# Perceiver block, one core: inputs stored in the order in which they are read, ctx given in both orientations

**Profile.** How to read it: one execution, slowest core, us unless ns; L and a number is a source line. 1 busy time by engine, 2 the same in 40 slices (tenths; PEclk the granted TensorE clock), 3 DMA queues, 4 the chain that set the end, 5 groups by cost and what they waited for, 6 DMA issues and landing times.

```text
span 371.5 us, 7208 instructions
## 1 busy us (share of the span) xinstructions
PE 358.7 (97%) x2492; PEld 316.9 (85%) x2492; DVE 279.1 (75%) x796; ACT 218.5 (59%) x466; POOL 57.0 (15%) x107
## 2 busy tenths in 40 slices
PE   5999999999999999999999999999999998799996
PEld 5777879999999998999998888888898997687985
DVE  4265787787787877878797795997578776698766
ACT  2445377656666566655664764788565752486543
POOL 2265011011010110101111230153200001200000
PEclk9999999999999999999999999999999999999999
DMA  6992020000000000000000000000510007600000
GB/s 195 344 303 69 0 88 0 2 0 3 0 0 0 0 0 0 0 2 1 3 0 2 1 2 1 2 0 3 188 40 2 2 2 233 220 0 3 2 15 14
DMA packets 12300, 16.15 MB, mean 43 GB/s; under 512 B 984, under 2 KB 7912, under 8 KB 12272
## 3 DMA queue, kind: packets, MB, share of 16 engines
q1 hardware_dynamic: 11984, 15.53, 13.0%
q10 hardware_dynamic: 288, 0.26, 0.2%
HBM read 15.53 MB, written 0.26 MB: 43 GB/s over the span
## 4 chain that ended last, share of the span: by engine, by line
PE 86%; DVE 5%; ACT 3%; issue 2%; DMA 2%; POOL 0%; SPq 0%; DVEq 0%; ACTq 0%; POOLq 0%
PE ps L1092 14%; PE ps L1072 8%; PE ps L1106 8%; PE ps L1073 8%; PE ps L1074 8%; PE ps L1108 8%; PE ps L1107 8%; PE ps L820 5%; PE ps L1013 4%; PE ps L839 3%; DMA wq_s<-in_L_xattn_Wq_dram 2%; PE ps L1021 2%; PE ps L1049 2%; ACT sm L482 1%; DVE scores L1298 1%
## 5 line engine op out<-in xcount | busy, mean ns | idle before, releaser
L1176 ACT ACTIVATE pT_hi<-ps 128x512 fp32r<-128x512 f32 x128 | 76.4, 597 | 92.7 <-PE ps L1092 87.6
L1289 DVE TENSOR_TENSOR pT_lo<-ps,pT_hi 128x512 fp32r<-128x512 f32 x128 | 88.4, 690 | 51.0 <-ACT pT_hi L1176 50.1
L1106 PE MATMUL ps<-pT_hi,ctx_hi 128*128 128x256 f32 x256 | 82.4, 322 | 0.0
L1092 PEld LDWEIGHTS ps<-ident,probs 128*128 128x128 f32 x512 | 63.3, 140 | 16.3 <-DVE pT_lo L1289 0.5
L1092 PE MATMUL ps<-ident,probs 128*128 128x128 f32 x512 | 76.7, 272 | 0.3 <-ACT probs L1186 0.3
L1186 ACT ACTIVATE probs<-scores,neg_max 128x1024 f32<-128x1024 f32 x64 | 73.1, 1142 | 0.1
L1108 PE MATMUL ps<-pT_hi,ctx_lo 128*128 128x256 f32 x256 | 71.9, 281 | 0.0
L1107 PE MATMUL ps<-pT_lo,ctx_hi 128*128 128x256 f32 x256 | 71.9, 281 | 0.0
L1298 DVE CUSTOM_DVE_ANT_0 scores<-ps,mask_bias,row_max 128x512 f32<-128x512 f32 x96 | 71.3, 742 | 0.2
L1072 PE MATMUL ps<-ctxT_hi,qs_hi 128*128 128x512 f32 x128 | 54.9, 429 | 1.2 <-DVE row_max L1298 1.2
L1073 PE MATMUL ps<-ctxT_lo,qs_hi 128*128 128x512 f32 x128 | 50.5, 394 | 0.0
(11 more groups left out here) (173 smaller groups left out, 502.1 us busy)
## 6 DMA issues: line engine op xcount, KB each, us to landing
gu_b<-_L_ffn_gate_up_proj_dram SPq DMA_DIRECT2D x5, 512.0 KB, 8.4
wq_s<-in_L_xattn_Wq_dram SPq DMA_DIRECT2D x4, 512.0 KB, 8.4
wo_s<-in_L_xattn_Wo_dram SPq DMA_DIRECT2D x1, 2048.0 KB, 9.1
gu_a<-_L_ffn_gate_up_proj_dram SPq DMA_DIRECT2D x3, 512.0 KB, 4.6
down_b__107<-in_L_ffn_down_proj_dram SPq DMA_DIRECT2D x6, 256.0 KB, 7.0
ctx_s<-in_ctx_dram SPq DMA_DIRECT2D x2, 512.0 KB, 9.4
w_qkv_s<-in_L_attn_w_qkv_dram SPq DMA_DIRECT2D x1, 768.0 KB, 4.2
wk_s<-in_L_xattn_Wk_dram SPq DMA_DIRECT2D x2, 256.0 KB, 5.4
```

What stands on the lines that cost most here:

```text
L1092: mm = pe.transpose(bank(4 + t % 2)[:, j * P:(j + 1) * P], probs[:, (a - d) % 2, h, kb * P:(kb + 1) * P], ident[:, :])
L1106: pe.matmul(u_bank, ch, hi, start=(kb == 0), stop=False)
L1176: act.activation(pT_hi[:, t % 4, :], bank(4 + t % 2), ACT.Copy).then_inc(hi_ready, 1)
L1289: dve.tensor_tensor(pT_lo[:, t % 4, :], bank(4 + t % 2), pT_hi[:, t % 4, :].bitcast(f32), ALU.subtract).then_inc(lo_ready, 1)
```

**Old kernel.**

| | before |
|---|---|
| median of 3 runs | 373.17 us (372.83 to 373.38) |
| profiled execution, its own time | 373.27 us |
| its span in the profile | 371.5 us |
| PE busy | 358.7 us (97%) |
| DVE busy | 279.1 us (75%) |
| ACT busy | 218.5 us (59%) |
| POOL busy | 57.0 us (15%) |
| PE share of the chain that ended last | 86% |
| HBM read | 15.53 MB |

**Reference program.**

```python
q = (text_hidden @ Wq).reshape(B, T_text, N_HEADS, HEAD_DIM).transpose(0, 2, 1, 3)
k = (vision_tokens @ Wk).reshape(B, T_vis, N_KV_HEADS, HEAD_DIM).transpose(0, 2, 1, 3)
v = (vision_tokens @ Wv).reshape(B, T_vis, N_KV_HEADS, HEAD_DIM).transpose(0, 2, 1, 3)
k = jnp.repeat(k, GROUPS, axis=1)
v = jnp.repeat(v, GROUPS, axis=1)
scores = jnp.einsum('bhtd,bhsd->bhts', q, k) / scale
scores = jnp.where(mask, scores, -jnp.inf)
attn = jax.nn.softmax(scores, axis=-1)
out = jnp.einsum('bhts,bhsd->bhtd', attn, v)
return out.transpose(0, 2, 1, 3).reshape(B, T_text, N_HEADS * HEAD_DIM) @ Wo
```

**Modification.** The host stores Wq, Wo, Wk, Wv, ctx, the router weight and the gate/up bias in the order in which SBUF holds them (Wk, Wv, router and bias turned), and passes ctx a second time, turned. The kernel loads them as they are. The task list keeps only hT, q and qp. Raw ctx and raw ctxT are loaded into the places of ctx_lo and ctxT_lo; ScalarE rounds each of 16 parts (128x512) into hi, and GpSimd subtracts in place. Parts 0 to 3 are ctxT of batch 0 (rounded after q task 3), 4 to 7 ctx of batch 0 (after the last q task), 8 to 15 those of batch 1 (in the steps of pairs 0 and 1). The order of the loads changes too.

```diff
-        prep = [("wkT", 0), ("hT", 0), ("q", 0), ("q", 1), ("wkT", 1), ("qp", 0), ("ctx", 0), ("ctx", 1),
-                ("q", 2), ("qp", 1), ("ctx", 2), ("ctx", 3), ("q", 3), ("qp", 2), ("q", 4), ("qp", 3),
-                ("q", 5), ("ctx", 4), ("qp", 4), ("q", 6), ("ctx", 5), ("qp", 5), ("q", 7), ("ctx", 6), ("qp", 6),
-                ("ctx", 7), ("qp", 7), ("wvT", 0), ("wvT", 1), ("small", 0)]
+        prep = [("hT", 0), ("q", 0), ("q", 1), ("qp", 0), ("q", 2), ("qp", 1), ("q", 3), ("qp", 2), ("q", 4), ("qp", 3),
+                ("q", 5), ("qp", 4), ("q", 6), ("qp", 5), ("q", 7), ("qp", 6), ("qp", 7)]
+        def ctx_part(j):
+            b, n = j // 8, j % 4
+            if j // 4 % 2 == 0:
+                keys = slice(n * 512, (n + 1) * 512)
+                return ctxT_s[:, b, keys], ctxT_hi[:, b, keys], ctxT_lo[:, b, keys]
+            blocks = slice(b * KB + 4 * n, b * KB + 4 * n + 4)
+            return tuple(w[:, blocks, :].rearrange("p k c -> p (k c)") for w in (ctx_s, ctx_hi, ctx_lo))
...
             sp.dma_start(xt[:, :, :], x.rearrange("b t d -> t b d")).then_inc(x_in, 16)
+            wq_part(0)
+            wk_part(0)
+            wq_part(1)
+            wk_part(1)
+            wq_part(2)
+            ctx_load(0, True)
+            wq_part(3)
...
+            sp.dma_start(wvT[:, :, :], WvT).then_inc(wv_in, 16)
+            sp.dma_start(wo_s[:, :, :], Wo).then_inc(wo_in, 16)
+            ctx_load(0, False)
...
+            ctx_load(1, True)
+            ctx_load(1, False)
...
             def split_ctx(j):
+                raw, hi, lo = ctx_part(j)
                 pool.wait_ge(ctx_rounded, j + 1)
+                pool.tensor_tensor(lo, raw, hi.bitcast(f32), ALU.subtract).then_inc(ctx_split, 1)
...
-            for j in range(4, 8):
+            for j in range(4, 16):
                 split_ctx(j)
...
-            keep_clock(8)
+            keep_clock(12)
...
             banks_free(0, 1)
+            pe.wait_ge(ctx_split, 4)
...
                     pe.wait_ge(ctx_split, 8)
+                    pe.wait_ge(small_in, 16 * 5)
+                if a == G:
+                    pe.wait_ge(ctx_split, 16)
...
+            def round_ctx(j):
+                raw, hi, lo = ctx_part(j)
+                if j % 4 == 0:
+                    act.wait_ge(ctx_in[j // 4], 16)
+                act.activation(hi, raw, ACT.Copy).then_inc(ctx_rounded, 1)
...
+                act.activation(qT[:, n % 2, :], bk, ACT.Copy).then_inc(prep_act, 1)
+                if n == 3:
+                    for j in range(4):
+                        round_ctx(j)
+            for j in range(4, 8):
+                round_ctx(j)
...
                 for i in range(8):
+                    if a == 0 and i >= 4:
+                        round_ctx(4 + i)
+                    if a == 1 and i < 4:
+                        round_ctx(12 + i)
...
-                    dve.tensor_tensor(ctxT_lo[:, n // 4, keys], bk, ctxT_hi[:, n // 4, keys].bitcast(f32),
-                                      ALU.subtract).then_inc(prep_dve, 1)
```

More of the change, by code:

```diff
@@ L4, with perceiver_block @@
 import math
-def perceiver_block(nc, x, ctx, mask, Wq, Wk, Wv, Wo, w_qkv, w_out, q_gain, router_w, router_b,
-                    gate_up, gate_up_bias, down, down_bias, rope, out):
+def perceiver_block(nc, x, ctx, ctxT, mask, Wq, WkT, WvT, Wo, w_qkv, w_out, q_gain, router_wT_, router_b,
+                    gate_up, gate_up_biasT, down, down_bias, rope, out):
     f32, i32, f32r, bf16, u8 = mybir.dt.float32, mybir.dt.int32, mybir.dt.float32r, mybir.dt.bfloat16, mybir.dt.uint8
@@ L20, in perceiver_block @@
     B, T, D = x.shape
-    KEYS, DV = ctx.shape[1], ctx.shape[2]
+    DV, KEYS = ctxT.shape[0], ctxT.shape[2]
     DC = D // P
-    H = Wq.shape[1] // P
-    G = Wk.shape[1] // P
+    H = Wo.shape[1]
+    G = WkT.shape[1]
     KB = KEYS // P
@@ L131, in perceiver_block @@
         o = r_p()
-        wq_s = sb("wq_s", [P, DC, H * P], f32, o)
+        wq_s = sb("wq_s", [P, 4, DC, H * P // 4], f32, o)
         wo_s = sb("wo_s", [P, H, D], f32, o)
         o = r_sm()
-        wk_s = sb("wk_s", [P, G * P], f32, o)
-        wv_s = sb("wv_s", [P, G * P], f32, o)
         wkT = sb("wkT", [P, G, P], f32, o)
-        o = r_pt()
-        ctx_s = sb("ctx_s", [P, B * KB, P], f32, o)
+        ctx_s = sb("ctx_s", [P, B * KB, P], f32, r_ctx(B * KB * P * 4))
+        ctxT_s = sb("ctxT_s", [P, B, KEYS], f32, r_ctx(3 * B * KB * P * 4))
         o = r_late()
@@ L144, in perceiver_block @@
         hT0 = sb("hT0", [P, DC, B * T], f32, o)
-        gu_bias = sb("gu_bias", [E, TWO_I], f32, o)
-        router_s = sb("router_s", [E, D], f32, o)
         wp_lo = sb("wp_lo", [P, H, D], f32r, r_late())
@@ L220, in perceiver_block @@
         x_in, wk_in, mask_in = sem("x_in"), [sem(f"wk_in{n}") for n in range(2)], sem("mask_in")
-        ctx_in = [sem(f"ctx_in{n}") for n in range(3)]
+        ctx_in = [sem(f"ctx_in{n}") for n in range(4)]
         wq_in = [sem(f"wq_in{i}") for i in range(4)]
@@ L240, in perceiver_block @@
         sums_ready, inv_ready = sem("sums_ready"), sem("inv_ready")
-        prep = [("wkT", 0), ("hT", 0), ("q", 0), ("q", 1), ("wkT", 1), ("qp", 0), ("ctx", 0), ("ctx", 1),
-                ("q", 2), ("qp", 1), ("ctx", 2), ("ctx", 3), ("q", 3), ("qp", 2), ("q", 4), ("qp", 3),
-                ("q", 5), ("ctx", 4), ("qp", 4), ("q", 6), ("ctx", 5), ("qp", 5), ("q", 7), ("ctx", 6), ("qp", 6),
-                ("ctx", 7), ("qp", 7), ("wvT", 0), ("wvT", 1), ("small", 0)]
-        on_act = {"q", "wvT", "wkT"}
+        prep = [("hT", 0), ("q", 0), ("q", 1), ("qp", 0), ("q", 2), ("qp", 1), ("q", 3), ("qp", 2), ("q", 4), ("qp", 3),
+                ("q", 5), ("qp", 4), ("q", 6), ("qp", 5), ("q", 7), ("qp", 6), ("qp", 7)]
         def engines_of(task):
             kind, n = task
[L251 to L255, removed]
+            return {"hT": ("hT",), "q": ("act",), "qp": ("dve",)}[kind]
+        def ctx_part(j):
[5 more added lines that the diff above has]
+            return tuple(w[:, blocks, :].rearrange("p k c -> p (k c)") for w in (ctx_s, ctx_hi, ctx_lo))
         def evacuated(task):
@@ L847, in _, with wk_part @@
         def _(sp):
-            ctx_v = ctx.rearrange("b (k p) d -> p b k d", p=P)
-            wq_v = Wq.rearrange("(c p) n -> p c n", p=P)
-            half, w = G * P // 2, H * P // 4
             def wq_part(i):
-                sp.dma_start(wq_s[:, :, i * w:(i + 1) * w], wq_v[:, :, i * w:(i + 1) * w]).then_inc(wq_in[i], 16)
+                sp.dma_start(wq_s[:, i], Wq[:, i]).then_inc(wq_in[i], 16)
+            def wk_part(i):
+                sp.dma_start(wkT[:, i * G // 2:(i + 1) * G // 2, :], WkT[:, i * G // 2:(i + 1) * G // 2]).then_inc(wk_in[i], 16)
@@ L856, in _, with ctx_load @@
+            def ctx_load(b, turned):
+                if turned:
+                    sp.dma_start(ctxT_s[:, b, :], ctxT[:, b]).then_inc(ctx_in[2 * b], 16)
+                else:
+                    sp.dma_start(ctx_s[:, b * KB:(b + 1) * KB, :], ctx[:, b]).then_inc(ctx_in[2 * b + 1], 16)
             sp.dma_start(xt[:, :, :], x.rearrange("b t d -> t b d")).then_inc(x_in, 16)
-            sp.dma_start(wk_s[:, 0:half], Wk[:, 0:half]).then_inc(wk_in[0], 16)
             wq_part(0)
-            sp.dma_start(wk_s[:, half:2 * half], Wk[:, half:2 * half]).then_inc(wk_in[1], 16)
@@ L860, in _ @@
-            sp.dma_start(ctx_s[:, 0:KB // 2, :], ctx_v[:, 0, 0:KB // 2]).then_inc(ctx_in[0], 16)
+            wk_part(0)
             wq_part(1)
-            sp.dma_start(ctx_s[:, KB // 2:KB, :], ctx_v[:, 0, KB // 2:KB]).then_inc(ctx_in[1], 16)
-            for i in range(2, 4):
-                wq_part(i)
+            wk_part(1)
+            wq_part(2)
+            ctx_load(0, True)
+            wq_part(3)
             sp.dma_start(mask_u8[:, :, :].rearrange("p b n -> p (b n)"), mask.rearrange("b n -> (b n)").partition_broadcast(P))\
@@ L871, in _ @@
+            sp.dma_start(gu_biasT[:, :, :, :], gate_up_biasT).then_inc(small_in, 16)
+            sp.dma_start(router_wT[:, :, :], router_wT_).then_inc(small_in, 16)
             sp.dma_start(router_bb[:, :], router_b.partition_broadcast(P)).then_inc(small_in, 16)
@@ L873, in _ @@
             sp.dma_start(rope_s[:, :, :], rope).then_inc(small_in, 16)
-            sp.dma_start(wo_s[:, :, :], Wo.rearrange("(h p) n -> p h n", p=P)).then_inc(wo_in, 16)
+            ctx_load(1, True)
+            ctx_load(1, False)
             sp.dma_start(w_out_s[:, :, :], w_out.rearrange("(c p) n -> p c n", p=P)).then_inc(attn_w_in, 16)
@@ L919, in split_ctx @@
             def split_ctx(j):
-                part = slice(4 * j, 4 * j + 4)
+                raw, hi, lo = ctx_part(j)
                 pool.wait_ge(ctx_rounded, j + 1)
-                pool.tensor_tensor(ctx_lo[:, part, :], ctx_s[:, part, :], ctx_hi[:, part, :].bitcast(f32), ALU.subtract)\
-                    .then_inc(ctx_split, 1)
+                pool.tensor_tensor(lo, raw, hi.bitcast(f32), ALU.subtract).then_inc(ctx_split, 1)
```

(54 more changed lines are left out.)

**Outcome.** New time over old: 0.9854, so faster.

The changed kernel takes 367.60 us (median of 4 runs, 367.51 to 368.11) against 373.27 us before (372.83 to 373.84): ratio 0.9854, 95% interval 0.9840 to 0.9869, 5.7 us less. The profiled execution took 368.11 us, with a span of 366.3 us (before: 371.5). It was the slowest of the four (the others took 367.51 to 367.64 us), so the two profiles lie 5.2 us apart and not 5.7.

The account below looks back on a forecast made before the run. The prediction took TensorE to bound the preparation stage: 6.2 us off its chain plus 0.6 us for Wq gain 6.8 us, ScalarE's roundings lose 1.5 us. 373.2 - 6.8 + 1.5 = 367.9 us; predicted 367.8 us, range 366.0 to 370.2.

Parts of the forecast that it names:

- TensorE's work that left the preparation stage: Preparation stage: TensorE bounds it, so transposes removed and the first qp's shorter wait move everything behind forward, 6.2 us.
- 3.5 us was counted for ctx: Preparation stage, TensorE: eight ctx transpose tasks of 0.44 us removed from the chain of waits, 3.5 us gained.
- Wv's 0.87 us: Preparation stage, TensorE: the Wv transposes removed from the chain of waits, 0.87 us gained.
- the small inputs' 0.57: Preparation stage, TensorE: the small transposes removed from the chain of waits, 0.57 us gained.
- the first qp task's wait for Wk (1.2 us): Preparation stage: first qp no longer waits for Wk's second half to be turned and copied, 12.85 to 14.08 us, 1.2 us.
- that the first scores follow the last preparation task at once: End of preparation: scores of pair 0 follow behind TensorE's q, qp and transpose tasks; no loss counted there.
- 1.5 us lost to ScalarE's roundings in pairs 0 and 1: Pairs 0 and 1: eight batch 1 roundings, 5.0 us, move there; about five, 3.1 us, meet little idle time; 1.5 us lost.
- late exponentials: Pairs 0 and 1: about five roundings fall ahead of the ScalarE exponentials that pair 1's transposes wait for.
- Wq's first quarter: Before the q tasks: loaded ahead of Wk, it shortens TensorE's former 1.55 us idle wait; 0.6 us counted.
- Loads of 2 MB more: Loads: batch 0's turned ctx lands near 14 us, the straight one near 28 us, each just before ScalarE wants it.
- slack on GpSimd: GpSimd's splits of ctx have slack; no time was counted for them.
- the slower outcome that the prediction named: Pairs 0 and 1: all twelve roundings after the q tasks, 7.5 us, block TensorE, 373.9 us; chance of slower 0.03.

**Why the prediction was right.**

The prediction was 367.8 us (its sum gives 367.9; range 366.0 to 370.2, faster 0.94); 367.60 us was measured. Its main mechanism held, but the number is that close partly by luck: two errors of about 0.7 us, of opposite signs, cancel.

**Main cause: TensorE's work that left the preparation stage.** The prediction said that TensorE sets the pace of the preparation, so that the transposes taken off it (of ctx, Wv and the small inputs) count in full. That held: the stretch from the first q product to the first scores of pair 0 went from 27.49 to 22.00 us, 5.49 us less, where the whole profile is 5.2 us shorter. With 32 transposes put back in the places of ctx's, as idle work on TensorE and with no load or copy restored, the changed kernel took 371.13 us, 3.5 us more, where 3.5 us was counted for ctx (its profile has 3.35 us of it). With 32 products of twice the length it took 374.78 us, 7.2 us more for 7.1 us put in. The other shares, Wv's 0.87 us, the small inputs' 0.57 and the first qp task's wait for Wk (1.2 us), were not tried one by one; the trace has them gone, and the first qp task follows the second q task directly, at 12.29 us.

**The step that missed: that the first scores follow the last preparation task at once.** The sum had no new wait there. In fact the shorter task list ends with a qp task in PSUM bank 0, into which the first scores go, so TensorE sat idle for 0.90 us until VectorE had copied it (the old list ended with other tasks in other banks). The stage therefore gave 5.49 us instead of about 6.2 (6.2 less 0.9 is 5.3; of the other 0.2 us, 0.12 are two more transposes of the small inputs that the sum left out, and the rest lies in slightly shorter qp tasks). With the preparation's banks shifted, so that its last task lay elsewhere, the idle time was gone, the stretch from the first q product to the third group of pair 1's probability transposes was 1.13 us shorter, and the kernel took 367.05 us.

**The term that was too large: 1.5 us lost to ScalarE's roundings in pairs 0 and 1.** That roundings of batch 1 on ScalarE hold up TensorE was right; 0.83 us was measured (18.09 to 18.92 us from the first scores to that group). With these roundings done by GpSimd the stretch was 18.15 us again, though the total, 367.83 us, didn't resolve it. Most roundings fell into pauses in which ScalarE had waited for TensorE. The path was another one than forecast, too: the prediction had the transposes of pair 1 wait for late exponentials. In the trace ScalarE's last copy of w' came 0.83 us later, counted from the first scores (16.09 us behind them instead of 15.26); VectorE waited for it and copied the next scores later, and TensorE stood still for 0.60 us until their bank was free. The two errors, 0.75 us too much gained (6.8 forecast, 6.05 measured at the first scores) and 0.67 us too much lost, cancel.

**Wq's first quarter, 0.6 us.** The prediction counted this for a shorter wait for the first load of Wq. The first q product came 0.56 us earlier (9.13 to 8.57). The load did come earlier: with Wq stored and ordered as before, the first q product waited 0.98 us for it again, at 9.55 us, and the kernel took 369.25 us. But the load is no longer what ends last. The warm-up, longer by four products, runs until 7.34 us and holds the transposes of x, 0.66 us later than before. Shortening it did not win that back: with eight warm-up products the kernel took 369.11 us, and in its profile TensorE ran the next products slowly (1.11 instead of 0.66 us for the transposes of x, 4.30 instead of 3.72 us for the first two q tasks). So the 0.56 us is the sum of an earlier load and a later warm-up, and it comes near the 0.6 us by luck: the prediction had only the load.

**Loads of 2 MB more, and slack on GpSimd.** No engine waited for turned or straight ctx. The straight one of batch 0 was rounded from 28.33 us, right behind ScalarE's last q copy, so it had landed. Nothing came of the slower outcome that the prediction named, 373.9 us with all twelve late roundings holding up TensorE.

**Behind 50 us nothing changed:** from pair 1's third transpose group to the end it is 316.8 us in both profiles, and 316.8 to 317.0 us in those of all six variants of the changed kernel.

**What to carry to other kernels.**

Where the chain of waits runs through one engine without a break, work taken off that engine counts about one for one (3.5 us of transposes put back were 3.35 us in the trace), and it can be tested cheaply by putting idle work of the same length back. When a task list gets shorter, look again at which PSUM bank its last task ends in and who uses that bank next; that cost 0.9 us here and one constant would have avoided it. Work moved onto an engine with idle time costs only what lands in front of the few instructions that others wait for: of eight roundings, 5.0 us, 0.83 us was left.

**What the hardware showed that was not expected.**

GpSimd's subtraction of 128x512 usually takes 1.29 us, but one of them took 3.31 us while VectorE turned the mask (uint8) into bf16, and VectorE's own instruction took 2.96 us instead of 2.28. GpSimd, changed kernel, the line's durations, then VectorE's instruction:

```profile
L927 POOL TENSOR_TENSOR ctxT_lo<-ctxT_s,ctxT_hi x8: 1264/1290/3312, 18.7 to 43.8; 128x512 fp32r<-128x512 f32 x8
```

```profile
L1217 DVE TENSOR_SCALAR mask_bias<-mask_u x1: 2955/2955/2955, 21.6 to 21.6; 128x4096 bf16<-128x4096 uint8 x1
```

Before the change the two did not meet. The Trainium skill's page "SBUF — State Buffer", section "SBUF: two separate sides", says that VectorE and GpSimd share a port pair as an exclusive lock: whichever starts first has it for its whole instruction and the other blocks, when VectorE's instruction runs in a 2-port perf mode or reads two SBUF inputs. The rows agree in their times. VectorE's instruction began at 21.61 us, while GpSimd's third subtraction (21.15 to 22.4) was running, and took 0.67 us longer than before the change; the fourth began at 22.38, while VectorE's ran (until 24.57), and took 2.02 us longer than usual. Which mode VectorE's instruction ran in, no row shows. Here neither stood on the chain.

The same twelve warm-up products of 24 instructions took 5.49 us in the profile of the changed kernel, 4.98 us in that with shifted banks and 4.50 us in that with 32 transposes put in, at a recorded clock of 1.00 in all three, and the q tasks began at 8.57, 8.05 and 7.86 us, with the same work before them. By their rows four or five of these instructions begin in each half microsecond at first and six or seven later, between half and two thirds of the time for each; the pace changes at about 5.4, 6.3 and 7.3 us in the profiles with 32 transposes, with shifted banks and of the changed kernel. The Trainium skill's page "TensorE: Matmul & The Clock Gate", section "What you observe", has a row of bf16 products run slow at first and then almost twice as fast, with a moment of change that differs by up to 500 ns either way from run to run. The two paces agree with it, here for float32; the moment of change lies further apart here, by 1.9 us between these three profiles, and the measurement decides. The recorded clock shows neither. The difference in the start, 0.7 us between these three profiles, is as large as the small effects sought, which is why those were read from stretches that begin at the first q product or at the first scores.

The transfers ran at 414 GB/s between 9 and 13 us, where they had run at 340 before the change:

```profile
9.00:13.00 4.00, 4.00 (x19) 3.13 (x18) 0.00 (x0) 1.19 (x2) 0.00 (x0) 1.00 1.01 414
```

```profile
9.00:13.00 4.00, 3.87 (x20) 3.44 (x20) 0.00 (x0) 0.74 (x2) 0.00 (x0) 1.00 1.06 340
```

The first line is of the changed kernel; the last two numbers of each are the DMA share and GB/s. The larger pieces are the likely reason, but no run here changed them alone. With only Wq in its old pieces and order, 236 GB/s were moved between 5 and 9 us instead of 325, and 410 between 9 and 13 us.
